# Decay exponents broadcast by DMA from a DRAM scratch tensor instead of one-hot matmuls, in a graph layer with a state-space block

**Profile.** The page is one execution under the profiler, slowest core; times in us unless marked ns, Lnnn a source line. Parts: engine busy times, 40 slices in busy tenths (PEclk is TensorE's granted clock), DMA queues, the critical chain, the costliest instruction groups (busy, mean ns, idle before and its releaser), DMA issues.

```text
span 179.2 us, 3490 instructions; the slowest of 8 cores (179.2 to 179.9 us)
## 1 busy us (share of the span) xinstructions
PE 157.2 (88%) x1016; PEld 100.5 (56%) x1016; DVE 133.2 (74%) x446; ACT 127.8 (71%) x318; POOL 77.0 (43%) x117
## 2 busy tenths in 40 slices
PE   0001699999999999999999999999999999999994
PEld 0000354665575464545546666645777768587784
DVE  0334665866879897333995899999999999979783
ACT  2142173799689595137699967998989897799943
POOL 8900222210452367020042346116677378649742
PEclk9999999999999999999999999999999999999999
DMA  3999999999999910000003000210000600031012
GB/s 48 293 299 338 304 299 323 312 328 306 320 343 278 306 48 0 0 0 0 0 4 88 0 2 5 62 26 0 4 0 4 148 0 4 2 90 58 5 58 61
DMA packets 11330, 21.34 MB, mean 119 GB/s; under 512 B 1200, under 2 KB 4528, under 8 KB 11312
## 3 DMA queue, kind: packets, MB, share of 16 engines
q1 hardware_dynamic: 11312, 21.12, 39.2%
HBM read 18.50 MB, written 1.05 MB: 109 GB/s over the span
## 4 chain that ended last, share of the span: by engine, by line
PE 58%; DVE 17%; DMA 14%; issue 4%; SPq 3%; ACT 2%; POOL 1%; POOLq 0%; DVEq 0%; ACTq 0%
PE bank L1362 23%; DMA work<-in_adj 14%; PE bank L1436 7%; DVE graph L972 6%; PE bank L1347 5%; PE bank L1497 3%; PE bank L1507 3%; PE bank L1541 2%; PE bank L1387 2%; DVE graph L1013 2%; PE bank L1461 1%; PE bank L1402 1%; PE bank L1463 1%; SPq L310 1%; PE bank L1483 1%
## 5 line engine op out<-in xcount | busy, mean ns | idle before, releaser
L1362 PE MATMUL bank<-graph,xd 128*128 128x512 f32 x128 | 62.7, 610 | 4.7 <-DVE xd L848 4.6
L1362 PEld LDWEIGHTS bank<-graph,xd 128*128 128x128 f32 x128 | 22.5, 196 | 22.6 <-issue 16.6
L526 ACT ACTIVATE graph<-graph 128x512 f32<-128x512 f32 (+7 forms) x26 | 19.8, 762 | 18.2 <-DVE graph L818 13.6
L374 POOL TENSOR_TENSOR rsd<-deg,half 128x1 f32<-128x1 f32 x16 | 10.2, 640 | 43.1 <-DVE deg L834 43.0
L972 DVE SCALAR_TENSOR_TENSOR graph<-graph,w_late 128x512 f32<-128x512 f32 x36 | 26.1, 759 | 0.1
L533 ACT ACTIVATE graph<-bank 128x512 f32<-128x512 f32 (+3 forms) x36 | 18.4, 522 | 8.7 <-PE bank L1347 8.6
L815 DVE TENSOR_TENSOR graph<-graph,work 128x768 f32<-128x768 f32 (+6 forms) x15 | 11.6, 777 | 12.9 <-DMA work<-in_adj 12.8
L1436 PE MATMUL bank<-xnT,w_late 128*128 128x512 f32 x40 | 21.1, 615 | 0.0
L614 ACT ACTIVATE graph<-bank,ncum 128x128 f32<-128x128 f32 x64 | 18.4, 383 | 2.7 <-PE bank L1463 1.8
L1347 PEld LDWEIGHTS bank<-ident,graph 128*128 128x128 f32 x120 | 14.2, 141 | 10.2 <-issue 8.0
L407 POOL TENSOR_TENSOR graph<-Ex,graph 128x256 f32<-128x256 f32 x16 | 11.9, 742 | 17.1 <-ACT Ex L604 11.0
(11 more groups left out here) (121 smaller groups left out, 342.7 us busy)
## 6 DMA issues: line engine op xcount, KB each, us to landing
graph<-in_adj SPq DMA_DIRECT2D x5, 448.0 KB, 11.6
work<-in_adj SPq DMA_DIRECT2D x5, 384.0 KB, 15.4
graph<-in_adj SPq DMA_DIRECT2D x5, 384.0 KB, 15.8
work<-in_adj SPq DMA_DIRECT2D x7, 256.0 KB, 10.3
work<-in_adj SPq DMA_DIRECT2D x4, 448.0 KB, 10.2
work<-in_adj SPq DMA_DIRECT2D x5, 320.0 KB, 14.7
graph<-in_adj SPq DMA_DIRECT2D x5, 320.0 KB, 13.7
graph<-in_adj SPq DMA_DIRECT2D x6, 256.0 KB, 6.4
```

What stands on the lines that cost most here:

```text
L526: a_.activation(cols, cols, ACT.Relu, accum_out=rsp[:, j, slot:slot + 1]).then_inc(relu_done, 1)
L1362: ins = t_.matmul(p_lap[q][:, :], xd[:, k, :], S_[:, k, q * LT:(q + 1) * LT], start=(k == 0), stop=(k == KT - 1))
```

**Old kernel.**

- time, median of 3: 182.19 us
- the profiled execution's own time: 181.87 us
- its span, the slowest core: 179.9 us (cores 179.2 to 179.9)
- granted TensorE clock: 0.997 to 1.0 on all cores
- PE busy (page, span 179.2 us): 157.2 us, 88%
- DVE busy: 133.2 us, 74%
- ACT busy: 127.8 us, 71%
- POOL busy: 77.0 us, 43%
- DMA: 21.34 MB, mean 119 GB/s

**Computes.**

```python
# graph layer
A = relu((adj + adj.T) * 0.5); d = rsqrt(sum(A, axis=1))
g = relu((I - d[:, None] * A * d[None, :]) @ (layernorm(x) @ W))
x = x + g
# state-space block: 16 chunks of 128 tokens, H = 4 heads of 64, 64 states
z, xBC, dt = split(layernorm(x) @ W_in)
xh, B, C = split(silu(conv4(xBC)))
dt = softplus(dt + dt_bias); dA = -exp(A_log) * dt
cum = cumsum(dA)                       # inside a chunk, per head
L[l, s] = exp(cum[l] - cum[s]) if s <= l else 0
Y  = ((C @ B.T) * L) @ (xh * dt)       # inside the chunk
Y += (C * exp(cum)) @ state            # from the chunks before
state = exp(cum[-1]) * state + B.T @ (exp(cum[-1] - cum) * xh * dt)
Y = (Y + D * xh) * silu(z)
out = x + (Y * rsqrt(mean(Y * Y) + eps) * norm_w) @ W_out @ W_lin + b_lin
```

**Patch.** The cumulated sums stay float32. One PE transpose turns them into 16 rows, ScalarE copies the rows to SBUF, and one DMA writes them to a DRAM scratch tensor, `turned`. DMAs then read them back, broadcast to 128 partitions for L (512 KB for two chunks) and to 64 for each half of E (128 KB). POOL subtracts the column's own sum and clamps at zero, 64 operations of 128x128, in place; `exp_l` becomes one activation of 512 columns for each chunk, and `exp_e` one for two chunks. The clamp takes the place of the mask matrix, and VectorE multiplies C B^T with the triangle `upper` once for each chunk. L and E get four buffers instead of two. TensorE no longer runs `decay_e` and `decay_l`. The PSUM bank that they left goes to the projections (`p_ip2`), and the calls of all engines stand in a new order.

```diff
-        Ex = sb("Ex", [P, 2, 2, P])
+        Lx1 = sb("Lx1", [P, 2, H, P])
+        Lx = [Lx0[:, 0], Lx0[:, 1], Lx1[:, 0], Lx1[:, 1]]
+        Ex = sb("Ex", [P, 4, 2, P])
...
-        def ip_bank(p, i):
-            return p_out if i in (1, 3) and p >= ONE_BANK else p_ip
+        def ip_bank(i):
+            return p_ip2 if i in (1, 3) else p_ip
...
+            def turned_out(f):
+                sp.wait_ge(rows_done, f + 1)
+                sp.dma_start(turned[f, :, :], rows[:, :]).then_inc(rows_out, 16)
+
+            def slot_free(h, i, *sems):
+                if h > 0:
+                    for s in sems:
+                        sp.wait_ge(s, START[h - 1] + 2 * i + 2)
+
+            def decays_e(h, i):
+                sp.wait_ge(rows_out, 16 * h + 16)
+                slot_free(h, i, ce_done, state_done)
+                four = turned[h, :, :].rearrange("(c j hh) l -> hh c j l", j=2, hh=2)
+                for hh in range(2):
+                    sp.dma_start(Ex[hh * HD:(hh + 1) * HD, 2 * i:2 * i + 2, :, :],
+                                 over(four[hh, 2 * i:2 * i + 2, :, :], 0, HD)).then_inc(e_in[i][hh], 16)
+
+            def decays_l(h, i):
+                sp.wait_ge(rows_out, 16 * h + 16)
+                slot_free(h, i, m_done, xdd_done)
+                flat = turned[h, :, :].rearrange("(c r) l -> c (r l)", c=4)
+                sp.dma_start((Lx0, Lx1)[i].rearrange("p a h l -> p (a h l)"),
+                             over(flat[2 * i:2 * i + 2, :].rearrange("c m -> (c m)"), 0, P)).then_inc(l_in[i], 16)
...
+            def differences(h, c):
+                pool.wait_ge(l_in[c // 2], 16 * h + 16)
+                for hh in range(H):
+                    own = Lx[c][:, hh, :]
+                    ins = g_.tensor_scalar(own, own, ncum[:, h, c * H + hh:c * H + hh + 1], 0.0, ALU.subtract, ALU.max)
+                ins.then_inc(diff_done, 1)
...
-            def exp_e(h, c):
-                n, cb = START[h] + c, (START[h] + c) % 2
-                act.wait_ge(e_mm, n + 1)
-                wait(act, ce_done, n - 1)
-                wait(act, state_done, n - 1)
-                a_.activation(Ex[:, cb, :, :], p_e[:, 0:2 * P].rearrange("p (j l) -> p j l", j=2),
-                              ACT.Exp, scale=-1.0).then_inc(e_exp, 1)
+            def exp_e(h, i):
+                for hh in range(2):
+                    act.wait_ge(e_in[i][hh], 16 * h + 16)
+                own = Ex[:, 2 * i:2 * i + 2, :, :]
+                a_.activation(own, own, ACT.Exp, scale=-1.0).then_inc(e_exp, 1)
             def exp_l(h, c):
-                act.wait_ge(diff_mm, n + 1)
-                wait(act, m_done, n - 1)
-                wait(act, xdd_done, n - 1)
-                for hh in range(H):
-                    ins = a_.activation(Lx[:, cb, hh, :], p_diff[:, hh * P:(hh + 1) * P], ACT.Exp, scale=-1.0,
-                                        bias=ncum[:, h, c * H + hh:c * H + hh + 1])
-                ins.then_inc(l_exp, 1)
+                act.wait_ge(diff_done, START[h] + c + 1)
+                a_.activation(Lx[c], Lx[c], ACT.Exp, scale=-1.0).then_inc(l_exp, 1)
...
-            def cum_part(f, n):
...
+            def cums(f):
+                dve.wait_ge(cum_mm, f + 1)
+                wait(dve, turn_mm, f)
+                dve.wait_ge(consts_pool, 2)
+                v_.tensor_scalar(ncum[:, f, :], p_front[:, 32:48], -1.0, None, ALU.mult).then_inc(ncum_done, 1)
...
+            def masked(h, c):
+                n, cb = START[h] + c, (START[h] + c) % 2
+                dve.wait_ge(g_mm, n + 1)
+                g = p_tg[cb][:, 384:512]
+                v_.tensor_tensor(g, g, upper[:, :], ALU.mult).then_inc(mask_done, 1)
...
-            def parts_t(f):
-                pe.wait_ge(parts_done, f + 1)
-                t_.transpose(p_cumT, parts[:, :, :].rearrange("p a b -> p (a b)"), identb[:, :]).then_inc(parts_mm, 1)
+            def turn(f):
+                pe.wait_ge(ncum_done, f + 1)
+                t_.transpose(p_turn, ncum[:, f:f + 8, :].rearrange("p a b -> p (a b)"), ident[:, :]).then_inc(turn_mm, 1)
...
-            def decay_e(h, c):
...
-            def decay_l(h, c):
```

More of the change, by code:

```diff
@@ L159, in gnn_mamba @@
         at0 += 4 * N
-        Lx = room[:, at0:at0 + 2 * H * P].rearrange("p (a h l) -> p a h l", a=2, h=H)
+        Lx0 = room[:, at0:at0 + 2 * H * P].rearrange("p (a h l) -> p a h l", a=2, h=H)
         CE = room[:, at0 + 2 * H * P:at0 + 2 * H * P + 4 * P].rearrange("p (a j l) -> p a j l", a=2, j=2)
+        at0 += 2 * H * P + 4 * P
+        rows = room[0:16, at0:at0 + P]
+        v_dt, nab, e_dt = (room[:, at0 + P + 16 * i:at0 + P + 16 * (i + 1)] for i in range(3))
+        ch = room[:, at0 + P + 48:at0 + P + 96].rearrange("p (a b) -> p a b", a=3)
         CG = sb("CG", [P, 2, GT])
         Mx = sb("Mx", [P, 2, H, P])
-        below = sb("below", [P, P], BF16)
-        Ex = sb("Ex", [P, 2, 2, P])
+        Lx1 = sb("Lx1", [P, 2, H, P])
+        Lx = [Lx0[:, 0], Lx0[:, 1], Lx1[:, 0], Lx1[:, 1]]
+        Ex = sb("Ex", [P, 4, 2, P])
         xdd = sb("xdd", [P, 2, 2, 2, HD])
@@ L175, in gnn_mamba @@
         w_in, w_gnn = late_of("W_in"), late_of("gnn_W")
-        wc = sb("wc", [P, 2, F])
+        wc = work[:, 2 * N + 2 * GT:2 * N + 2 * GT + 2 * F].rearrange("p (j f) -> p j f", j=2)
         w_early = xnT[:, 0, 0:sum(EARLY.values())]
@@ L256, in gnn_mamba @@
         cum_mm = sem("cum_mm")
-        split, parts_done, parts_mm, cumT_done = sem("split"), sem("parts_done"), sem("parts_mm"), sem("cumT_done")
+        ncum_done, turn_mm, rows_done, rows_out = sem("ncum_done"), sem("turn_mm"), sem("rows_done"), sem("rows_out")
+        e_in = [[sem(f"e_in{i}{hh}") for hh in range(2)] for i in range(2)]
+        l_in = [sem(f"l_in{i}") for i in range(2)]
         ip_mm = [sem(f"ip_mm{i}") for i in range(5)]
@@ L332, in _, with store @@
                     sp.dma_start(CC[hh * DS:(hh + 1) * DS, tokens(s)], xs[DS:2 * DS, 2, tokens(s)]).then_inc(cc_in[hh], 16)
[L333 to L336, removed]
+            def store(t):
+                sp.wait_ge(out_done, t + 1)
+                sp.dma_start(out[out_tokens(t), :].rearrange("(t p) f -> p t f", p=P),
+                             x1[:, OUT_START[t]:OUT_START[t + 1], :]).then_inc(stored, 16)
+            turned_out(0)
+            decays_l(0, 0)
+            decays_l(0, 1)
+            scaled_in(0)
+            decays_e(0, 0)
+            decays_e(0, 1)
+            turned_out(1)
+            decays_l(1, 0)
+            decays_e(1, 0)
+            scaled_in(1)
+            decays_l(1, 1)
+            decays_e(1, 1)
+            turned_out(2)
+            decays_l(2, 0)
+            decays_e(2, 0)
+            scaled_in(2)
+            decays_l(2, 1)
+            decays_e(2, 1)
+            turned_out(3)
+            decays_l(3, 0)
+            scaled_in(3)
+            decays_e(3, 0)
+            decays_l(3, 1)
+            store(0)
+            decays_e(3, 1)
+            store(1)
+            store(2)
+            store(3)
+            store(4)
+            store(5)
             sp.wait_ge(stored, 16 * NT)
@@ L356, in _ @@
                              pattern=[[1, P]], channel_multiplier=-1)
[L357 to L362, removed]
             g_.memset(dA[:, :], 0.0)
-            g_.memset(parts[:, :, :], 0.0)
-            g_.memset(cumT[:, :, :], 0.0)
+            g_.memset(ncum[:, :, :], 0.0)
             g_.memset(CG[:, :, :], 0.0)
@@ L406, in scaled_c @@
                 wait(pool, mid_mm, n - 1)
-                g_.tensor_tensor(CE[:, cb, :, :], Ex[:, cb, :, :], over(CC[:, n * P:(n + 1) * P], 1, 2),
+                g_.tensor_tensor(CE[:, cb, :, :], Ex[:, n % 4, :, :], over(CC[:, n * P:(n + 1) * P], 1, 2),
                                  ALU.mult).then_inc(ce_done, 1)
@@ L461, in _ @@
             rs2_pow(1)
+            differences(0, 0)
+            differences(0, 1)
+            differences(0, 2)
+            differences(0, 3)
+            decayed_x(0, 0)
             scaled_c(0, 0)
+            scaled_c(0, 1)
+            scaled_c(0, 2)
             bias(0)
-            decayed_x(0, 0)
+            decayed_x(0, 1)
             bias(1)
-            scaled_c(0, 1)
-            decayed_x(0, 1)
-            scaled_c(0, 2)
             rs2_pow(2)
@@ L471, in _ @@
             decayed_x(0, 3)
+            differences(1, 0)
+            differences(1, 1)
             scaled_c(0, 3)
+            scaled_c(1, 0)
+            scaled_c(1, 1)
             gate(0, 0)
@@ L475, in _ @@
             gate(0, 1)
-            scaled_c(1, 0)
+            differences(1, 2)
+            decayed_x(1, 1)
+            differences(1, 3)
             add_squares(0)
-            scaled_c(1, 1)
-            decayed_x(1, 1)
             rs2_pow(3)
             scaled_c(1, 2)
+            scaled_c(1, 3)
             decayed_x(1, 2)
+            rms_pow(0)
             decayed_x(1, 3)
-            rms_pow(0)
-            bias(2)
-            scaled_c(1, 3)
+            differences(2, 0)
```

(226 more changed lines are left out.)

478 lines of the change are left out of this document (173 added, 305 removed).

**Estimate beforehand.** TensorE was the limit, with VectorE nearly as much between 100 and 172 us: VectorE's 5.1 us idle, less 1 us masks and 1 us DRAM round trip, gives 3 us gained, 179.2 us; 8 in 10 between 175.5 and 185.

**Outcome.** The edit cost 14.8% of the run time.

The kernel after takes 209.05 us (median of four runs, 208.74 to 209.46) against 182.24 us beside it: a ratio of 1.148, 95% interval 1.145 to 1.151. That is 26.8 us slower. The forecast was 179.2 us. Each time given further on is the median of all executions and each ratio is of the fast ones alone: in some executions, three of the four without subtractions among them (the fourth took 188.1 us), the cores of one die took over 1% longer than those of the other at a lower clock.

A forecast was written before the change was run, and what follows sets the result against it.

The forecast's parts named there:

- The step that failed: POOL, stage from 86 us: 64 differences of 128x128 at 0.29 us each, 18.6 us, making POOL 67.5 us busy.
- The prediction's strongest rival: POOL, 130 to 172 us: nine chunks of differences add 10.4 to 13 us, POOL paces; near 187 us; slower overall 0.29.
- Less work for TensorE and ScalarE: Full stage: 112 decay matmuls leave TensorE, 10 us estimated; ScalarE's exponentials for L become 16, 8 us less work.
- VectorE as the limit: 100 to 172 us: VectorE's 5.1 us idle is the most that can be given back, less 1 us of masks.
- The round trip through DRAM: Hides behind products and earlier chunks in all groups but the first, where 1 us is allowed.

**Why the prediction was wrong.**

The forecast was 179.2 us, a gain of 3 us; the kernel became 26.8 us slower, 209.05 against 182.24 us. The main cause is the price of POOL's 64 subtractions of 128x128. With the subtractions left out and all else kept, DRAM round trip and order of calls included, the kernel took 190.4 us (188.1 to 191.5): 18.6 of the 26.8 us go with them. With a cheaper form on POOL, 16 subtractions of 128x512 without the clamp, it took 198.7 us. The other 8 us are only in part accounted for.

- **The step that failed: POOL's 64 subtractions priced "at the 0.29 us of its one-input operation of that shape", 18.6 us in all.** That row was one cast. In these runs shape and number of inputs do not fix the time on POOL; the operation counts too. The new form, subtract a per-partition sum and clamp, took 714 ns on a quiet core, the copy 292 ns, one subtraction of a constant 528 ns. In the kernel the mean was 0.80 us, 50.3 us in all, and POOL was busy 98.3 us in the stage and not 67.5. The trace of the kernel before already had an addition of a constant over 4 columns at 433 ns in the mean. The Trainium skill, GPSIMD Engine Reference, section 3.1, gives about 2.6 cycles per element for an operation of two inputs, which at its 1.2 GHz is an estimate of 1.1 us for 512 columns; the wide subtraction alone on POOL agrees with 1.04 us. Its best case of a tight loop, 0.77 us for 512 elements, is not what subtract and clamp reach here: 1.99 us.
- **The prediction's strongest rival was the right mechanism, at too low a price.** It had POOL pace the chunks between 130 and 172 us, at 187 us, and all outcomes slower by over 0.3% had a chance of 0.29. POOL was busy 39.9 of those 42 us, ScalarE's exponentials waited 17.4 us for it, and TensorE 7.1 us for operations that stand behind the subtractions in POOL's list. Its price of 13 us for nine chunks took the two-input rate, half of 0.74 us for 128 columns; at 0.80 us it is 29 us, on 30.2 already there. That cannot fit into 42 us.
- **Less work for TensorE and ScalarE: right in size, worth nothing here.** From 86 us to the end, ScalarE's busy time fell from 79.5 to 68.0 us. On a core at full clock without subtractions, TensorE's fell from 90.4 to 81.5 us. No time came of it, even with POOL freed: 190.4 us.
- **VectorE as the limit: right, but its term was too small.** The forecast counted on VectorE's 5.1 us of idle time, less 1 us for the new triangle masks. On the core at full clock VectorE had 2.6 us more work than before, not 1, since 36 unchanged operations of the convolution took 29.2 us in place of 26.1. All of those over 0.8 us, seven where there had been three, overlap with a two-input operation on POOL; no run separates the two, so that cause is likely and not shown.
- **The granted clock: a term that the sum did not have.** TensorE before the change was full, and all cores had a granted clock of 0.997 to 1.0. Without the decay matmuls it has gaps. In one execution without subtractions core 0 stayed at full clock and had a span of 181.5 us. Core 1 ran the same instructions 0.41 us later until 152 us; then eight matmuls took 1.12 us where core 0 took 0.66, the clock was 0.74 between 145 and 160 us, and its span was 189.3 us. The metric is the slowest core. In the kernel as changed, the clock behind 100 us was 0.83. The Trainium skill, TensorE: Matmul & The Clock Gate, Part 1, says that the throttled state is the default and activity releases it. The traces agree for an engine at rest: where TensorE had ended its work at 177 us, the clock was 0.50 from 185 us on. They do not show the default: before the change the first 10 us, with 0.44 us of matmuls, have a clock of 1.00.
- **What the clock did not do.** In the kernel as changed, 96 more transposes raised the clock behind 100 us from 0.83 to 0.91, and the time was 211.8 us and not less: POOL was the pace. Without subtractions, 48 more transposes, 6 us of work, left the time where it was (189.3 against 190.4 us). No run here had the lighter TensorE and a full clock on every core. So the clock's part is shown for single cores, and how much of the other 8 us it makes is open. It is not all: with no subtractions, the cores at 0.998 and more in the profiled execution had 180.3 to 184.7 us, against 179.2 to 179.9 before.
- **The round trip through DRAM: its later loads cost nothing, its start stays open.** The prediction allowed 1 us. A load of 512 KB landed after 4.4 to 4.9 us, the store of 8 KB after 1.7. Leaving out the loads of groups 1 to 3 changed nothing (191.3 against 190.4 us). The first group's 5.7 us stand in the chain; what they cost was not separated from the triangle masks and the new order of calls. Cores at full clock leave some 1 to 5 us for these and for VectorE's longer operations together.

**What to carry to other kernels.**

Price an operation moved to POOL by a row with the same operation, not the same shape; with no such row, take more than twice the copy (714 against 292 ns here) and see whether the engine still fits between its waits. A subtraction of a per-partition value is cheaper there as one wide two-input operation with a broadcast operand (1.04 us for 512 columns) than as four small ones with scalar operands (2.42 us, four times 604 ns). The wide form has no clamp; with it the four take 2.86 us, and a kernel that needs the clamp has to pay for it elsewhere. When work leaves a TensorE that had no gaps and a full clock, look at the clock of every core afterwards: the slowest core sets the time.

**What the runs showed that was not expected.**

- POOL alone, 128x128 float32: copy 292 ns, subtract a constant 528, subtract a per-partition value 604, constant and clamp 638, per-partition and clamp 714. With 512 columns the last takes 1,994 ns, that is 3.3 ns for each further column, against 1,038 ns in all for a two-input subtraction.
- Eight cores with one program ended 9.5 us apart in one execution (180.3 to 189.8 us), and in TensorE's timelines of two of them the first operations that differ clearly in length are matmuls, eight in 1.12 against 0.66 us, at the lower clock.
- Without subtractions, 96 transposes put into the stage, 10 us of TensorE's busy time, added 1 us, and 48, 6 us, none.
- VectorE's 36 convolution operations of 128x512, which the change does not touch, took 841 ns in the mean where they had taken 759, and the longest, 1.8 us, ran beside two two-input operations of POOL.
